# Moving the wide passes of one engine of a two-layer graph kernel to three other engines

## The chip, the cores and the metric

The kernel runs on one core of a Trainium2 chip. The metric is the device time of one execution in microseconds (us). The engines are TensorE (PE, with its weight loads as PEld), VectorE (DVE), ScalarE (ACT), GpSimd (POOL) and SyncE (SP); each works its own instruction queue in order and waits on semaphores for the others.

## The reference

A graph with N = 4096 nodes and 128 features, `adj` of 0 and 1 with one entry in 256 set:

```python
h = maximum(layernorm(x), 0)
g = h @ W0.T;  s_i = g @ a1;  s_j = g @ a2
e = leaky_relu(s_i[:, None] + s_j[None, :], 0.2)
x = x + softmax(where(adj > 0, e, -9e15), axis=1) @ g       # layer 0
h = maximum(layernorm(x), 0)
x = x + relu(((adj * adj) @ h) @ W1 + b1)                   # layer 1
```

A row of `adj` with no entry set gets equal weights, so its output is the mean of all nodes' features.

## The kernel before

Nodes lie in 32 blocks of 128 (one per row of partitions); `x` holds them all in SBUF. Destinations are worked in eight groups of 512. For each group, the sources go in eight chunks of four blocks. Layer 0 never forms the softmax: exp of a leaky sum is, for each sign of s_i + s_j, a product of a source factor and a destination factor. So every source block's features are kept twice, scaled by two source factors (`XA`, `XB`), and the adjacency of a chunk is split by sign into `pos` and `neg`. Each scaled feature is stored as two float16 halves, a high part and the rest.

**Group 0, the stage that the change touches most.** The centred and clipped features `hc` are made by ScalarE from `x` and the means (L404); `rs` is each node's inverse deviation, made by GpSimd (L267). `Gs` holds, per node, source factor times `rs`. For each of 16 pieces m (chunk c, sign k), GpSimd multiplies 512 columns of `hc` by `Gs` into a ring `hf` of four buffers (`scaled_f`, L289; the first piece is made by VectorE, L725), ScalarE rounds it into the high half (`high_of_f`, L465), and VectorE subtracts to get the low half (`low_of_f`, L630). For each chunk, ScalarE makes three and VectorE one of four comparison keys (`keys`, L430 and L621), and VectorE makes `pos` by an and (`split_pos`, L642) and `neg` by an exclusive or (`split_neg`, L649). `key`, `pos` and `neg` have two buffers each, so a split waits until PE has done the chunk before the last. PE then runs 48 matmuls (`chunk`, L895 to L899; the first chunk in its own order, L910 and L919). The order of VectorE's queue in group 0 is written out by hand:

```python
for c in range(NCH - 1):
    keys(0, c + 1, c + 1)
    low_of_f(2 * c + 2)
    split_pos(0, c + 1, c + 1)
    low_of_f(2 * c + 3)
    split_neg(0, c + 1, c + 1)
```

**The node sum.** The mean feature (`lone`) needs the sum of `hc * rs` over all nodes. GpSimd scales and adds, 512 columns at a time (`sum_hn`, L278 to L283), and PE sums over partitions in group 0 behind chunk 6 (L944). Between its early steps PE runs matmuls on constants (`warm`, L818).

**Scores.** s_i of the first twelve blocks comes from PE (`cols`) and is turned into rows for groups 0 to 2 (`row`, L845). The other twenty blocks' s_i is made late, by GpSimd, with one product over 2560 columns and a tree of seven additions (`late_scores`, L336 and L341), after all feature halves are made. Then they are transposed (L771), sent to DRAM and read back broadcast (L375, L378) for groups 3 to 7. The steps on `et` (`e_args`) give the destination factors `Es`.

**Groups 1 to 7.** The halves are ready, so a chunk is keys, split and matmuls. PE turns (`turn`, L926, behind chunk 1) and projects (`project`, L932, behind chunk 2) the finished group before; VectorE gathers it, adds the residual behind chunk 4 and makes statistics; GpSimd makes deviations; ScalarE normalises for layer 1. GpSimd also issues the loads of the adjacency, 256 KB each (L295): group 1's between the scalings of group 0, group 2's behind the late scores. Layer 1 follows from about 309 us (L978).

Of the kernel before, what the change touches and what calls it, by code (L numbers as in the profile page):

```python
# [44 lines left out]
P = 128  # L45
# [23 lines left out]
HF = 4  # L69
NT = 3  # L70
KACT = 3
WARM = 4
SUMS_EARLY = 3
# [20 lines left out]
def gat_sum_kernel(nc, x_in, adj_in, w0_in, w0t_in, a_in, w1_in, b1_in, out, s_dram):  # L94
    with ExitStack() as ctx:
        def sb(name, shape, dt):
            return ctx.enter_context(nc.sbuf_tensor(name, shape, dt))
# [35 lines left out]
        sj_raw = sb("sj_raw", [P, NJ], F32)  # L133
        s_cols = sb("s_cols", [P, 2 * NJ], F32)
# [26 lines left out]
        hf = work[:, 0:HF * IG]  # L161
        hT = work[:, 0:NT * IG]
        hn4 = work[:, HF * IG:(HF + 1) * IG]
        hsum = work[:, (HF + 1) * IG:(HF + 2) * IG]
        products = work[:, (HF + 2) * IG:]

# [5 lines left out]
        def sems(names):  # L172
            return [sem(n) for n in names.split()]
# [18 lines left out]
        si_added, si_late, si_squared, row_sent, row_here = sems("si_added si_late si_squared row_sent row_here")  # L192
# [6 lines left out]
        hf_first, hf_made, xab_high, xab_made = sems("hf_first hf_made xab_high xab_made")  # L199

        hn4_made, hsum_made, lone_summed, lone_made = sems("hn4_made hsum_made lone_summed lone_made")
# [49 lines left out]
        def _(pool):  # L251
# [17 lines left out]
            def four(t, c):  # L269
                return t[:, c * IG:(c + 1) * IG].rearrange("p (b f) -> p b f", f=F)  # L270

            def spread(t, o):
                return t[:, o:o + NB].unsqueeze(2).to_broadcast([P, NB, F])

            def sum_hn(c):
                pool.wait_ge(hc_made, c + 1)
                if c == 0:
                    p.tensor_tensor(four(hsum, 0), four(hc, 0), spread(rs, 0), ALU.mult).then_inc(hsum_made, 1)  # L278
                    return
                pool.wait_ge(hsum_made, c)  # L280
                p.tensor_tensor(four(hn4, 0), four(hc, c), spread(rs, c * NB), ALU.mult).then_inc(hn4_made, 1)
                pool.wait_ge(hn4_made, c)
                p.tensor_tensor(hsum, hsum, hn4, ALU.add).then_inc(hsum_made, 1)  # L283

            def scaled_f(m):
                c, k = divmod(m, 2)
                if m >= HF:
                    pool.wait_ge(xab_made, m - HF + 1)
                p.tensor_tensor(four(hf, m % HF), four(hc, c), spread(Gs, k * NJ + c * NB),  # L289
                                ALU.mult).then_inc(hf_made, 1)  # L290

# [39 lines left out]
            def late_scores():  # L331
                k = NJ - early
                pool.wait_ge(lone_summed, 1)
                pool.wait_ge(xab_made, 2 * NCH)
                prod = work[:, 0:k * F].rearrange("p (b f) -> p b f", f=F)
                p.tensor_tensor(prod, hc[:, early * F:].rearrange("p (b f) -> p b f", f=F),  # L336
                                wa[:, 0:F].unsqueeze(1).to_broadcast([P, k, F]), ALU.mult).then_inc(si_added, 1)
                half_of, n = F // 2, 1
                while half_of >= 1:
                    pool.wait_ge(si_added, n)  # L340
                    p.tensor_tensor(prod[:, :, 0:half_of], prod[:, :, 0:half_of], prod[:, :, half_of:2 * half_of],  # L341
                                    ALU.add).then_inc(si_added, 1)
                    half_of, n = half_of // 2, n + 1
                pool.wait_ge(si_added, n)
                p.tensor_tensor(s_cols[:, early:NJ], prod[:, :, 0], rs[:, early:], ALU.mult).then_inc(si_late, 1)

# [6 lines left out]
            for c in range(SUMS_EARLY):  # L353
                sum_hn(c)
            pool.wait_ge(g_made, 1)
            for m in range(1, HF):
                scaled_f(m)
            for m in range(HF, 2 * NCH):
                if m % 2 == 0 and m // 2 >= SUMS_EARLY:
                    sum_hn(m // 2)  # L360
                scaled_f(m)
                if m < HF + NCH:
                    load_adj(1, (m - HF,))
# [3 lines left out]
            late_scores()  # L367
            load_adj(2, range(NCH))
            pool.wait_ge(si_late, 1)
            e_args(early, NJ)  # L370
            deviations(0)
# [6 lines left out]
            pool.dma_start(s_row[:, NT * IG:], s_dram[NT * IG:].partition_broadcast(P)).then_inc(row_here, 16)  # L378
            for g in range(1, KEEP - 1):
                load_adj(g + 2, range(NCH))  # L380
                deviations(g)
# [13 lines left out]
        def _(act):  # L395
# [63 lines left out]
            def high_of_f(m):  # L459
                c, k = divmod(m, 2)  # L460
                if m == 0:
                    act.wait_ge(hf_first, 1)
                else:
                    act.wait_ge(hf_made, m)
                a((XA, XB)[k][:, c * NB:(c + 1) * NB, 0, 0:F],  # L465
                  hf[:, (m % HF) * IG:(m % HF + 1) * IG].rearrange("p (b f) -> p b f", f=F),
                  ACT.Copy).then_inc(xab_high, 1)
# [11 lines left out]
            for k, X in enumerate((XA, XB)):  # L479
                a(X[:, :, 0, F], Fs[:, k * NJ:(k + 1) * NJ], ACT.Copy, scale=SC).then_inc(f_high, 1)  # L480
            act.wait_ge(si_turned, 2)
            a(s_turned[:, :], aux[0][0:early, 0:P], ACT.Copy).then_inc(s_turned_made, 1)
            high_of_f(0)
# [34 lines left out]
            next_group(1)  # L518
            group(1)
            act.wait_ge(e_steps, 10)  # L520
            made_e(early, NJ)
            act.wait_ge(e_made, 2)
            for g in range(2, NG):
                if g == NT:
                    act.wait_ge(row_here, 16)
                next_group(g)
                group(g)
# [13 lines left out]
        def _(dve):  # L541
# [84 lines left out]
            def low_of_f(m):  # L626
                c, k = divmod(m, 2)
                X = (XA, XB)[k]
                dve.wait_ge(xab_high, m + 1)
                v.tensor_tensor(X[:, c * NB:(c + 1) * NB, 1, 0:F],  # L630
                                hf[:, (m % HF) * IG:(m % HF + 1) * IG].rearrange("p (b f) -> p b f", f=F),
                                X[:, c * NB:(c + 1) * NB, 0, 0:F], ALU.subtract).then_inc(xab_made, 1)
# [70 lines left out]
            def low_normal(g):  # L703
                dve.wait_ge(act_high, g + 1)
                for b in range(NB):
# [18 lines left out]
            dve.wait_ge(g_made, 1)  # L724
            v.tensor_tensor(hf[:, 0:IG].rearrange("p (b f) -> p b f", f=F),  # L725
                            hc[:, 0:IG].rearrange("p (b f) -> p b f", f=F),
                            Gs[:, 0:NB].unsqueeze(2).to_broadcast([P, NB, F]), ALU.mult).then_inc(hf_first, 1)
# [19 lines left out]
            v.tensor_copy(lone[:, 0:F], aux[1][:, P:2 * P]).then_inc(lone_made, 1)  # L747

            def group(g, late=False):
                t = g * NCH  # L750
                keys(g, 1, t + 1)
                split(g, 0, t, late)
                gather(g - 1, [0])
                gather(g - 1, [1])
                gather(g - 1, [2, 3])
                split(g, 1, t + 1, late)
                complete(g - 1)
                for c in range(2, NCH):
                    keys(g, c, t + c)
                    if c == NCH - 1 and not (isinstance(g, int) and g == NG - 1):  # L760
                        if not isinstance(g, int):
                            dve.wait_ge(row_here, 16)
                        keys(g + 1, 0, t + NCH)
                    split(g, c, t + c, late)
                    if c == 4:
                        residual(g - 1)
                    if c == 6:
                        low_normal(g - 1)
                    if c == 3 and isinstance(g, int) and g == 1:
                        dve.wait_ge(si_late, 1)  # L770
                        v.transpose(si_squares[:, :], s_cols[:, 0:NJ]).then_inc(si_squared, 1)  # L771
# [37 lines left out]
        def _(pe):  # L809
# [6 lines left out]
            def warm(n):  # L816
                for _ in range(n):
                    mm(aux[3][:, P:2 * P], ones[:, :], ones[:, :], start=True, stop=True, skip_group_check=True)  # L818
# [45 lines left out]
            warm(WARM)  # L864
# [7 lines left out]
            warm(WARM + 2)  # L872
            pe.wait_ge(s_turned_made, 2)
            row(1)
            warm(WARM)
# [62 lines left out]
            for c in range(1, NCH):  # L938
                chunk(0, c, c)
                if c == 6:  # L940
                    pe.wait_ge(hsum_made, NG)
                    pe.wait_ge(row_made, 2)
                    for b in range(NB):
                        last = mm(aux[1][:, P:2 * P], ones[:, :], hsum[:, b * F:(b + 1) * F], start=(b == 0),  # L944
                                  stop=(b == NB - 1), skip_group_check=True)
                    last.then_inc(lone_summed, 1)
# [91 lines left out]
```

## Time and profile before

| | |
|---|---|
| median of 3 runs | 431.06 us (429.89 to 432.43) |
| profiled execution: its time, its span | 432.55 us, 430.7 us |
| PE busy | 395.2 us, 92% |
| DVE busy | 248.0 us, 58% |
| ACT busy | 191.4 us, 44% |
| POOL busy | 128.6 us, 30% |

The span is what the profiler saw of the engines' work; the execution's time is 1.85 us longer. A busy share is an average over stages: in the first 95 us VectorE and GpSimd are busy nearly throughout and PE is not, and behind that PE is.

### The profile page before, as it was taken

How to read it: one execution, taken by the hardware profiler on the slowest of the kernel's cores; microseconds unless marked ns; L12 is line 12 of the kernel's file. 1: busy time of each engine (PE TensorE's matmuls, PEld its weight loads, DVE VectorE, ACT ScalarE, POOL GpSimd, SP SyncE). 2: the span in 40 equal slices, each digit the busy share in tenths (PEclk: the TensorE clock that was granted, in tenths of full speed). 3: DMA queues.
4: the chain of work that ended last, by engine and by line, in shares of the span. 5: the costliest groups of instructions: out<-in, count | busy, mean ns of one | idle time of the engine just before them, and what ended most of it. 6: DMA issues, size and time to landing. Idle time of an engine off the chain costs nothing.

```text
span 430.7 us, 9752 instructions
## 1 busy us (share of the span) xinstructions
PE 395.2 (92%) x3978; PEld 322.2 (75%) x3978; DVE 248.0 (58%) x636; ACT 191.4 (44%) x376; POOL 128.6 (30%) x180
## 2 busy tenths in 40 slices
PE   3868687579999999999999999999999999999997
PEld 3757576469989989989999999999754555544586
DVE  6899998876677677675776767677421111101111
ACT  4756455335665665675685585575120100000000
POOL 4989995891611402302012113001033100000000
PEclk9996988959999999999999999999999999999999
DMA  7987850039799990990065975700019998000000
GB/s 222 105 88 67 82 50 2 2 36 108 106 149 107 91 108 9 94 101 0 3 60 50 96 63 51 69 0 0 1 9 106 107 139 105 26 0 24 26 26 24
DMA packets 15126, 27.04 MB, mean 63 GB/s; under 512 B 1920, under 2 KB 2816, under 8 KB 14976
## 3 DMA queue, kind: packets, MB, share of 16 engines
q0 software_dynamic: 11792, 22.30, 52.0%
q1 hardware_dynamic: 3024, 4.39, 3.0%
q8 instruction: 12, 0.20, 0.2%
q10 hardware_dynamic: 288, 0.07, 0.1%
q14 instruction: 10, 0.08, 0.1%
HBM read 87.56 MB, written 2.11 MB: 208 GB/s over the span
## 4 chain that ended last, share of the span: by engine, by line
PE 75%; DVE 13%; issue 4%; ACT 4%; POOL 2%; DMA 1%; DVEq 0%; SPq 0%
PE aux L978 26%; PE acc L895 22%; PE acc L899 12%; PE acc L897 11%; DVE pos L642 4%; DVE key L621 3%; DVE neg L649 3%; ACT key L430 2%; PE acc L963 2%; PE aux L932 2%; DVE XAB L630 1%; POOL rs L267 1%; DMA x<-x_dram 1%; PE aux L926 1%; POOL M L295 1%
## 5 line engine op out<-in xcount | busy, mean ns | idle before, releaser
L895 PE MATMUL acc<-XAB,pos 128*128 128x258 f16 x1008 | 236.9, 278 | 20.3 <-DVE neg L649 11.9
L899 PE MATMUL acc<-XAB,neg 128*128 128x129 f16 x1008 | 228.1, 226 | 0.0
L897 PE MATMUL acc<-XAB,neg 128*128 128x129 f16 x1008 | 225.1, 223 | 0.0
L430 ACT ACTIVATE key<-s_now,bsj 128x512 fp8e4<-128x512 f32 x192 | 123.0, 710 | 35.5 <-DVE neg L649 32.6
L895 PEld LDWEIGHTS acc<-XAB,pos 128*128 128x128 fp8e4 x1008 | 102.6, 102 | 22.2 <-issue 11.7
L899 PEld LDWEIGHTS acc<-XAB,neg 128*128 128x128 fp8e4 x1008 | 100.4, 100 | 14.5
L897 PEld LDWEIGHTS acc<-XAB,neg 128*128 128x128 fp8e4 x1008 | 99.5, 99 | 0.2
L642 DVE TENSOR_TENSOR pos<-M,key 128x512 uint32<-128x512 uint32 x64 | 53.1, 829 | 57.7 <-PE acc L899 48.1
L978 PE MATMUL aux<-M,h 128*128 128x512 fp8e4 x384 | 84.2, 379 | 0.0
L978 PEld LDWEIGHTS aux<-M,h 128*128 128x128 f16 x384 | 37.6, 98 | 43.5
L799 DVE TENSOR_TENSOR tt<-acc,b 128x128 f32<-128x128 f32 x32 | 7.3, 284 | 90.6 <-PE acc L963 90.6
L537 ACT ACTIVATE uT<-aux 128x512 f32<-128x512 f32 (+2 forms) x10 | 5.1, 512 | 99.4 <-PE aux L978 92.1
L295 POOL DMA_DIRECT2D M<-adj_dram x64 | 35.4, 574 | 44.7 <-DVE neg L649 44.7
L649 DVE TENSOR_TENSOR neg<-M,pos 128x512 uint32<-128x512 uint32 x64 | 46.2, 723 | 1.9
L306 POOL TENSOR_SCALAR gve<-gmv 128x4 f32<-128x4 f32 x8 | 2.5, 313 | 133.5 <-DVE gmv L700 133.5
L621 DVE TENSOR_SCALAR key<-s_row,nsj 128x512 uint8 (+1 forms) x64 | 40.0, 632 | 0.0
L436 ACT ACTIVATE u<-acc,Es 128x129 f32<-128x129 f32 x32 | 11.8, 369 | 39.3 <-PE acc L899 39.3
L978 PE MATMUL aux<-XAB,h 128*128 128x128 fp8e4 (+2 forms) x256 | 28.8, 272 | 0.0
L978 PEld LDWEIGHTS aux<-XAB,h 128*128 128x128 f16 x256 | 19.9, 98 | 8.3
L446 ACT ACTIVATE tt<-x,gnm 128x128 f32<-128x128 f32 x32 | 10.2, 389 | 28.4 <-POOL grs L309 28.4
L630 DVE TENSOR_TENSOR XAB<-M,XAB 128x512 f16<-128x512 f32 x16 | 21.7, 1358 | 0.0
L289 POOL TENSOR_TENSOR M<-M,Gs 128x512 f32<-128x512 f32 x15 | 20.7, 1387 | 2.5 <-DVE XAB L630 2.0
(107 smaller groups left out, 309.8 us busy)
## 6 DMA issues: line engine op xcount, KB each, us to landing
M<-adj_dram POOLq DMA_DIRECT2D x64, 256.0 KB, 7.5
XAB<-adj_dram POOLq DMA_DIRECT2D x16, 256.0 KB, 18.9
x<-x_dram SPq DMA_DIRECT2D x8, 256.0 KB, 4.8
out_dram<-x SPq DMA_DIRECT2D x7, 256.0 KB, 2.0
s_row<-s_dram POOLq DMA_DIRECT2D x1, 1280.0 KB, 7.0
out_dram<-x SPq DMA_DIRECT2D x1, 128.0 KB, 1.8
out_dram<-x SPq DMA_DIRECT2D x2, 64.0 KB, 1.5
w<-w_dram ACTq DMA_DIRECT2D x1, 64.0 KB, 4.0
```

What stands on the lines that cost most here:

```text
L289: p.tensor_tensor(four(hf, m % HF), four(hc, c), spread(Gs, k * NJ + c * NB), ALU.mult).then_inc(hf_made, 1)
L295: pool.dma_start(to[:, c * CH:(c + 1) * CH].bitcast(F8), adj_in[g * P:(g + 1) * P, c * CH:(c + 1) * CH]).then_inc(adj_here[c], 16)
L430: last = a(key[:, o + k * IG:o + (k + 1) * IG].bitcast(F8), s_now[:, :], ACT.Relu, bias=bsj[:, j:j + 1], scale=BIG, saturate=False)
L436: a(u[:, b * W:(b + 1) * W], acc[b][:, 0:W], ACT.Copy, scale=Es[:, ds(g * NB + b, 1)]).then_inc(u_high, 1)
L621: last = v.tensor_scalar(key[:, o + k * IG:o + (k + 1) * IG], s_row[:, ds(g * IG, IG)], nsj[:, j:j + 1], float(KEY), ALU.is_gt, ALU.mult)
L630: v.tensor_tensor(X[:, c * NB:(c + 1) * NB, 1, 0:F], hf[:, (m % HF) * IG:(m % HF + 1) * IG].rearrange("p (b f) -> p b f", f=F), X[:, c * N ...
L642: v.tensor_tensor(pos[:, o:o + CH].bitcast(U32), m, key[:, o:o + CH].bitcast(U32), ALU.bitwise_and).then_inc(pos_made, 1)
L649: v.tensor_tensor(neg[:, o:o + CH].bitcast(U32), m, pos[:, o:o + CH].bitcast(U32), ALU.bitwise_xor).then_inc(neg_made, 1)
L895: mm(acc[b][:, 0:2 * W], dp, XA[:, j, :, :].rearrange("p k w -> p (k w)"), start=first, stop=end, skip_group_check=True)
L897: mm(acc[b][:, 2 * W:3 * W], dn, XB[:, j, 0, :], start=False, stop=False, skip_group_check=True)
L899: last = mm(acc[b][:, 2 * W:3 * W], dn, XB[:, j, 1, :], start=False, stop=end, skip_group_check=True)
L978: last = mm(aux[r % 4][:, 0:nb * P], h2[:, (2 * j + k) * F:(2 * j + k + 1) * F], src[:, j * IG + b0 * P:j * IG + (b0 + nb) * P].bitcast(F8 ...
```

## The change

GpSimd keeps only narrow passes and the issuing of loads. `scaled_f`, its ring `hf`, `sum_hn` on GpSimd, GpSimd's `late_scores` and `warm` go. ScalarE writes each high half directly from `hc`, four passes of 128 columns with a column of `Gs` as scale. VectorE writes each low half as `hc * Gs - high`, again four passes. PE sums the nodes by 32 matmuls, with a column of `rs` spread as the stationary operand, in four places of its queue. VectorE makes the twenty late scores by multiply-and-reduce, five in each of chunks 2 to 5 of group 1, and scales them at chunk 6. The loads of groups 1 and 2 are issued in one run after the first narrow passes on `et`; `deviations(0)` moves ahead of the wait for the late scores; ScalarE's second `made_e` moves from behind group 1 to the head of group 3.

```diff
 # GpSimd
             p.tensor_scalar(rsc[:, :], rs[:, :], SC, 0.0, ALU.mult, ALU.add).then_inc(rsc_made, 1)
-            for c in range(SUMS_EARLY):
-                sum_hn(c)
-            pool.wait_ge(g_made, 1)
-            for m in range(1, HF):
-                scaled_f(m)
-            for m in range(HF, 2 * NCH):
-                if m % 2 == 0 and m // 2 >= SUMS_EARLY:
-                    sum_hn(m // 2)
-                scaled_f(m)
-                if m < HF + NCH:
-                    load_adj(1, (m - HF,))
             pool.wait_ge(less_max, 1)
             pool.wait_ge(si_made, 2)
             e_args(0, early)
-            late_scores()
+            load_adj(1, range(NCH))
             load_adj(2, range(NCH))
+            deviations(0)
             pool.wait_ge(si_late, 1)
             e_args(early, NJ)
-            deviations(0)
 # ScalarE
             def high_of_f(m):
                 c, k = divmod(m, 2)
-                if m == 0:
-                    act.wait_ge(hf_first, 1)
-                else:
-                    act.wait_ge(hf_made, m)
-                a((XA, XB)[k][:, c * NB:(c + 1) * NB, 0, 0:F],
-                  hf[:, (m % HF) * IG:(m % HF + 1) * IG].rearrange("p (b f) -> p b f", f=F),
-                  ACT.Copy).then_inc(xab_high, 1)
+                for j in range(c * NB, (c + 1) * NB):
+                    last = a((XA, XB)[k][:, j, 0, 0:F], hc[:, j * F:(j + 1) * F], ACT.Copy,
+                             scale=Gs[:, k * NJ + j:k * NJ + j + 1])
+                last.then_inc(xab_high, 1)
+            act.wait_ge(g_made, 1)
+            high_of_f(0)
             act.wait_ge(si_turned, 2)
             a(s_turned[:, :], aux[0][0:early, 0:P], ACT.Copy).then_inc(s_turned_made, 1)
-            high_of_f(0)
             high_of_f(1)
 # VectorE
                 dve.wait_ge(xab_high, m + 1)
-                v.tensor_tensor(X[:, c * NB:(c + 1) * NB, 1, 0:F],
-                                hf[:, (m % HF) * IG:(m % HF + 1) * IG].rearrange("p (b f) -> p b f", f=F),
-                                X[:, c * NB:(c + 1) * NB, 0, 0:F], ALU.subtract).then_inc(xab_made, 1)
+                for j in range(c * NB, (c + 1) * NB):
+                    last = v.scalar_tensor_tensor(X[:, j, 1, 0:F], hc[:, j * F:(j + 1) * F],
+                                                  Gs[:, k * NJ + j:k * NJ + j + 1], X[:, j, 0, 0:F],
+                                                  ALU.mult, ALU.subtract)
+                last.then_inc(xab_made, 1)
+            def late_scores(k):
+                for j in range(early + k * LATE, early + (k + 1) * LATE):
+                    last = v.tensor_tensor_reduce(
+                        out=products[:, (j - early) % QB * F:((j - early) % QB + 1) * F],
+                        in0=hc[:, j * F:(j + 1) * F],
+                        in1=wa[:, 0:F], scale=1.0, scalar=0.0, op0=ALU.mult, op1=ALU.add,
+                        accum_out=si_raw[:, j:j + 1])
+                last.then_inc(si_scored, 1)
...
-                    if c == 3 and isinstance(g, int) and g == 1:
+                    if isinstance(g, int) and g == 1 and 2 <= c < 6:
+                        late_scores(c - 2)
+                    if isinstance(g, int) and g == 1 and c == 6:
+                        dve.wait_ge(si_scored, 4)
+                        v.tensor_tensor(s_cols[:, early:NJ], si_raw[:, early:NJ], rs[:, early:NJ],
+                                        ALU.mult).then_inc(si_late, 1)
                         dve.wait_ge(si_late, 1)
                         v.transpose(si_squares[:, :], s_cols[:, 0:NJ]).then_inc(si_squared, 1)
 # TensorE (SUMS = (8, 16, 24))
+            def sum_hn(lo, hi):
+                for j in range(lo, hi):
+                    last = mm(aux[3][:, 0:F], rs[:, j:j + 1].to_broadcast([P, P]), hc[:, j * F:(j + 1) * F],
+                              start=(j == 0), stop=(j == NJ - 1), skip_group_check=True)
+                if hi == NJ:
+                    last.then_inc(lone_summed, 1)
             cols(2)
-            warm(WARM)
+            pe.wait_ge(hc_made, 2)
+            pe.wait_ge(x_devs, 1)
+            sum_hn(0, SUMS[0])
             pe.wait_ge(smax_made, 1)
...
-            warm(WARM + 2)
+            pe.wait_ge(hc_made, NG)
+            pe.wait_ge(x_devs, XQ)
+            sum_hn(SUMS[0], SUMS[1])
             pe.wait_ge(s_turned_made, 2)
             row(1)
-            warm(WARM)
+            sum_hn(SUMS[1], SUMS[2])
...
                 chunk(0, c, c)
-                if c == 6:
-                    pe.wait_ge(hsum_made, NG)
-                    pe.wait_ge(row_made, 2)
-                    for b in range(NB):
-                        last = mm(aux[1][:, P:2 * P], ones[:, :], hsum[:, b * F:(b + 1) * F], start=(b == 0),
-                                  stop=(b == NB - 1), skip_group_check=True)
-                    last.then_inc(lone_summed, 1)
+                if c <= 4:
+                    sum_hn(SUMS[2] + 2 * (c - 1), SUMS[2] + 2 * c)
```

## Rows read from the trace of the kernel before

**Rows 1.** Timeline of PE: start us, us, engine, line, tiles; `turn`, groups 1 to 3.

```profile
99.26 0.60 PE L926 MATMUL aux<-ident,u 128*128 128x128 f32 x4
...
130.26 0.60 PE L926 MATMUL aux<-ident,u 128*128 128x128 f32 x4
...
161.25 0.60 PE L926 MATMUL aux<-ident,u 128*128 128x128 f32 x4
```

**Rows 2.** Timeline of PE: the last matmuls of group 0, chunk 7.

```profile
80.41 0.22 PE L899 MATMUL acc<-XAB,neg 128*128 128x129 f16 x1
...
80.64 0.22 PE L899 MATMUL acc<-XAB,neg 128*128 128x129 f16 x1
```

**Rows 3.** Timeline of VectorE in group 0: one chunk (one `low_of_f` left out).

```profile
53.38 0.68 DVE L649 TENSOR_TENSOR neg<-M,pos 128x512 uint32<-128x512 uint32 x1
53.98 1.26 DVE L621 TENSOR_SCALAR key<-s_row,nsj 128x512 uint8<-128x512 f32 x1
55.16 1.97 DVE L630 TENSOR_TENSOR XAB<-M,XAB 128x512 f16<-128x512 f32 x1
57.05 1.75 DVE L642 TENSOR_TENSOR pos<-M,key 128x512 uint32<-128x512 uint32 x1
...
60.17 0.68 DVE L649 TENSOR_TENSOR neg<-M,pos 128x512 uint32<-128x512 uint32 x1
```

**Rows 4.** Timeline of GpSimd in the same chunk.

```profile
56.65 1.61 POOL L283 TENSOR_TENSOR M<-M 128x512 f32<-128x512 f32 x1
```

**Rows 5.** Timelines of GpSimd and of VectorE at the border to group 1.

```profile
77.33 5.60 POOL L336 TENSOR_TENSOR M<-M,wa 128x2560 f32<-128x2560 f32 x1 [6.01 <-PE aux L944]
...
77.49 5.72 DVE L621 TENSOR_SCALAR key<-s_row,nsj 128x512 uint8<-128x512 f32 x1
```

**Rows 6.** Table by windows: length, busy time (instructions) by engine, PEclk, DMA share, GB/s.

```profile
30.00:32.00 2.00, 0.17 (x2) 0.14 (x2) 2.00 (x4) 1.59 (x3) 1.25 (x3) 0.58 0.23 23
...
42.00:44.00 2.00, 2.00 (x17) 1.68 (x15) 2.00 (x2) 1.88 (x4) 1.92 (x2) 0.51 1.05 102
44.00:46.00 2.00, 1.79 (x24) 1.52 (x22) 2.00 (x2) 0.00 (x0) 2.00 (x2) 1.00 1.07 99
```

**Rows 7.** Timelines of VectorE and GpSimd where GpSimd makes no wide pass.

```profile
15.16 0.29 DVE L574 CUSTOM_DVE_ANT_0 M<-M,wa 128x128 f32<-128x128 f32 x1
...
113.22 1.13 DVE L706 SCALAR_TENSOR_TENSOR h<-tt,grs,h 128x128 f16<-128x128 f32 x4
...
115.88 4.25 POOL L295 DMA_DIRECT2D M<-adj_dram  x8
...
116.85 0.48 DVE L621 TENSOR_SCALAR key<-s_row,nsj 128x512 uint8 x1
```

**Rows 8.** Timeline of ScalarE: first Exp, copies, scaled halves of layer 1, keys.

```profile
25.59 0.23 ACT L476 ACTIVATE Fs<-et 128x32 f32<-128x32 f32 x1 [0.40 <-DVE et L718]
...
25.97 0.48 ACT L480 ACTIVATE XAB<-Fs 128x32 f16<-128x32 f32 x2
...
33.41 0.57 ACT L492 ACTIVATE s_row<-aux 128x512 f32<-128x512 f32 x1
...
111.47 1.28 ACT L451 ACTIVATE h<-tt,grs 128x128 f16<-128x128 f32 x4
112.65 1.93 ACT L430 ACTIVATE key<-s_now,bsj 128x512 fp8e4<-128x512 f32 x3
114.49 0.22 ACT L456 ACTIVATE Es<-et 128x40 f32<-128x40 f32 x1
```

**Rows 9.** Timeline of PE ahead of group 0: fp32 matmuls.

```profile
20.17 2.06 PE L818 MATMUL aux<-ones 128*128 128x128 f32 x8
23.09 0.80 PE L867 MATMUL aux<-tt,ones 128*128 128x128 f32 x2 [0.87 <-DVE tt L612]
...
27.81 1.16 PE L818 MATMUL aux<-ones 128*128 128x128 f32 x8
```

**Rows 10.** Timeline of VectorE ahead of group 0: the first key pass.

```profile
23.32 1.30 DVE L621 TENSOR_SCALAR key<-s_row,nsj 128x512 uint8<-128x512 f32 x1
```

More of the change, by code:

```diff
@@ L68 @@
 HB = NJ // XH
-HF = 4
 NT = 3
 KACT = 3
-WARM = 4
-SUMS_EARLY = 3
+SUMS = (8, 16, 24)
+LATE = (NJ - NT * NB) // 4
 BIG = 2.0 ** 90
@@ L133, in gat_sum_kernel @@
         sj_raw = sb("sj_raw", [P, NJ], F32)
+        si_raw = sb("si_raw", [P, NJ], F32)
         s_cols = sb("s_cols", [P, 2 * NJ], F32)
@@ L160, in gat_sum_kernel @@
         work = M[:, (SLOTS - 2) * NJ * IG:(SLOTS - 1) * NJ * IG].bitcast(F32)
-        hf = work[:, 0:HF * IG]
         hT = work[:, 0:NT * IG]
-        hn4 = work[:, HF * IG:(HF + 1) * IG]
-        hsum = work[:, (HF + 1) * IG:(HF + 2) * IG]
-        products = work[:, (HF + 2) * IG:]
+        products = work[:, NT * IG:NT * IG + QB * F]
         acc = [ps(f"acc{b}") for b in range(NB)]
@@ L190, in gat_sum_kernel @@
             "si_made si_turned s_turned_made row_summed row_made")
-        si_added, si_late, si_squared, row_sent, row_here = sems("si_added si_late si_squared row_sent row_here")
+        si_scored, si_late, si_squared, row_sent, row_here = sems("si_scored si_late si_squared row_sent row_here")
         dve_steps, sj_made, smax_made, smax_spread, less_max = sems(
@@ L197, in gat_sum_kernel @@
         f_made, rsc_made, g_made, f_high, f_cols = sems("f_made rsc_made g_made f_high f_cols")
-        hf_first, hf_made, xab_high, xab_made = sems("hf_first hf_made xab_high xab_made")
-        hn4_made, hsum_made, lone_summed, lone_made = sems("hn4_made hsum_made lone_summed lone_made")
+        xab_high, xab_made = sems("xab_high xab_made")
+        lone_summed, lone_made = sems("lone_summed lone_made")
         e_steps, e_made = sems("e_steps e_made")
@@ L267, in x_deviations @@
                 p.tensor_tensor(rs[:, r], ve[:, r], half[:, :], ALU.pow).then_inc(x_devs, 1)
[L269 to L290, printed above, removed]
             def load(g, c, n, to):
@@ L329, in e_args @@
                 e_step(p.tensor_scalar(d, d, 1.0, 0.0, ALU.mult, ALU.min))
[L331 to L345, printed above, removed]
             early = NT * NB
@@ L378, in _ @@
             pool.dma_start(s_row[:, NT * IG:], s_dram[NT * IG:].partition_broadcast(P)).then_inc(row_here, 16)
+            pool.wait_ge(lone_summed, 1)
             for g in range(1, KEEP - 1):
@@ L517, in _ @@
             act.wait_ge(row_made, NT)
[L518 to L523, printed above, removed]
+            for g in range(1, NG):
                 if g == NT:
+                    act.wait_ge(e_steps, 10)
+                    made_e(early, NJ)
+                    act.wait_ge(e_made, 2)
                     act.wait_ge(row_here, 16)
@@ L723, in _ @@
                             rsc[:, :].unsqueeze(1).to_broadcast([P, 2, NJ]), ALU.mult).then_inc(g_made, 1)
[L724 to L727, printed above, removed]
             split_pos(0, 0, 0)
@@ L746, in _ @@
             dve.wait_ge(lone_summed, 1)
-            v.tensor_copy(lone[:, 0:F], aux[1][:, P:2 * P]).then_inc(lone_made, 1)
+            v.tensor_copy(lone[:, 0:F], aux[3][:, 0:F]).then_inc(lone_made, 1)
             def group(g, late=False):
@@ L814, in _ @@
             pe.reg_mov(banks_due, 1)
-            def warm(n):
-                for _ in range(n):
-                    mm(aux[3][:, P:2 * P], ones[:, :], ones[:, :], start=True, stop=True, skip_group_check=True)
+            def sum_hn(lo, hi):
[4 more added lines that the diff above has]
+                    last.then_inc(lone_summed, 1)
             pe.wait_ge(a_spread, 2)
```

## The prediction

> **What bounds the kernel now.** I read the page first: TensorE (PE) is busy for nine tenths of the span, but the rows of tenths have holes before 95 us and none worth having after. So the second reading is PE's own rhythm, the transposes of `turn` (L926), issued once in every destination group behind its second chunk. From group 1 on they are 31.0 us apart [rows 1]; the rest of the kernel is set by PE, and no part of the edit reaches it. The first `turn` comes at 99.26. PE ended group 0 at 80.64 + 0.22 = 80.86 [rows 2], so group 1's first two chunks took 18.4 us. One chunk is 16 steps of 0.228 us, 3.65 us [rows 2]; two would be 7.3. About 11 us are lost there, and group 0, from the first Exp at 25.59 [rows 8] to 80.86, takes 55 us, for eight chunks that PE could do in 29.
>
> Third, VectorE in group 0: one chunk lasts from the end of one `split_neg` to that of the next, 60.17 − 53.38 = 6.8 us, without a gap: a key pass 1.26, two `low_of_f`, a `split_pos` 1.75, a `split_neg` 0.68 [rows 3]. The form of 0.68 us appears there as 1.97 and 1.75. GpSimd's timeline beside it says why: an add of 512 columns runs from 56.65 for 1.61 us, and the `split_pos` that starts at 57.05 ends at 58.80, about its own free length behind it [rows 4]. The two engines take turns. VectorE's chain, stretched by GpSimd, is the bound of group 0.
>
> Fourth, the border: GpSimd's one multiply of 2560 columns in `late_scores` runs from 77.33 for 5.60 us, and VectorE's key pass from 77.49 takes 5.72; half a microsecond of work holds the first split of group 1 [rows 5]. Last, the clock: granted 0.58 in 30 to 32, where PE worked 0.17 us, and again 0.51 in 42 to 44 although PE worked without a break, back at 1.00 in 44 to 46 [rows 6]; PE idled, fell to 1.2 GHz, and came back to 2.4 GHz only behind unbroken work.
>
> **The change, part by part.** *GpSimd's passes go* (15 scalings, 15 for the node sum, the tree of `late_scores`). What they cost is what they did to VectorE, so I price VectorE alone: the key 0.48 beside GpSimd's load issues, a 512-wide pass 0.68, as `split_neg` has it [rows 3, 7]. GpSimd keeps small passes and 16 load issues (groups 1 and 2), now in one run after `less_max`. For these the row is 0.48 for a key pass at 116.85, inside a run of eight issues that lasts 4.25 from 115.88 [rows 7]: no stretch, so I add nothing. The Trainium skill, page "SBUF — State Buffer", section "Who interferes with whom", says a tensor_scalar in its two-port mode and GpSimd's descriptor writing shut each other out; by it a key pass could wait for one issue in each of the three chunks that the 16 issues span, an estimate of at most 2 us instead of 0, and the trace does not agree at 116.85.
>
> *Feature halves on ScalarE.* A `high_of_f` becomes four 128-wide passes with a column scale. The trace has this form at L451: four from 111.47 until the keys begin at 112.65, 0.295 each. Three keys take 112.65 to 114.49, 1.84 [rows 8]. A chunk needs 8 × 0.295 + 1.84 = 4.2 us, and waits for no other engine's scaling any more.
>
> *Feature halves on VectorE.* `low_of_f` becomes four scalar_tensor_tensor, the form of L706: 1.13 for four [rows 7]. A chunk: 2 × 1.13 + 0.48 + 2 × 0.68 = 4.1, less the overlap of neighbours; I take 3.8. By itself this is more than two free 512-wide passes (1.36 us), and affordable only because GpSimd is gone. ScalarE, with 4.2, is the next bound of group 0.
>
> *Node sums on PE.* 32 fp32 matmuls. The trace counts two instructions for one fp32 matmul (`warm(4)` shows x8), 0.26 us each at 20.17 and 0.145 each at 27.81 [rows 9]. The first eight stand ahead of the matmul that spreads the maximum, and the path goes through it: 16 × 0.145 to 16 × 0.26 is 2.3 to 4.1 us, so it starts at 22.5 to 24.3 instead of 23.09 [rows 9]. Then 0.80 for it and about 0.6 for the maximum, subtraction and hand-overs; before, the key pass of 1.30 at 23.32 stood in that way too [rows 10]. The first Exp, at 25.59 before [rows 8], comes between 23.9 and 25.7. PE was still slow there in the row, so I take 25.5: nothing gained. The second and third eight replace ten `warm` matmuls and fill PE's wait for the first features. The last eight, two behind each of chunks 1 to 4, add 4 × 0.145 = 0.6 to a chunk of 3.65: 4.2, level with ScalarE. The eight instructions of L944 go.
>
> *Sum of group 0,* from the first Exp, along ScalarE's queue: Exps and two column copies, 25.59 to 25.97 plus 0.48, 0.9; 64 slices × 0.295, 18.9; seven key triples, 12.9; two row copies of 0.57 and one narrower copy, taken as 1.4 together [rows 8]. That gives 34.1. Behind the last keys come `split_pos`, one `low_of_f` and `split_neg` on VectorE, 2.4, and PE's last chunk, 3.65: 40.2 us. Group 0 ends at 25.5 + 40.2 = 65.7.
>
> *Border.* ScalarE makes group 1's first keys while VectorE and PE finish chunk 7, as at every later border, so I give it what two chunks need, 7.3 us, and 0.1. The first `turn` comes at 73.2 instead of 99.26.
>
> *Late scores on VectorE.* Twenty tensor_tensor_reduce, five in each of chunks 2 to 5 of group 1, at most 0.29 each [rows 7]: 1.45 per chunk beside 1.8 us of key and splits, under PE's 3.65. Only chunk 4 has the residual as well; there the splits have a chunk's lead from the two buffers, and I cost it at nothing. Without that cover it is up to 5.8 us. Scores come later than before, at chunk 6, but their row is read at group 3, more than a group later. GpSimd's `deviations(0)` moves ahead of the wait for the scores, so normalisation of group 0 does not queue behind it; the load of group 3 does, and has group 2's 31 us.
>
> *Sum.* 99.26 − 73.2 = 26.1 us. The profiled execution took 432.55 (span 430.7); 432.55 − 26.1 = 406.5. That execution stands 1.5 above the median of 431.06, so I forecast **405 us**.
>
> **The rivals.** (1) *Clock up and down in group 0.* PE still pauses some tenths of a microsecond in most chunks. At 0.51 a chunk takes about 7.3, 3.1 over ScalarE's period; half of the seven chunks would add 11 us: 416. For it: the row at 42 to 44. Against: there PE had idled far longer before, and the pauses left are short. The Trainium skill, "TensorE: Matmul & The Clock Gate", section "A second HAM failure mode: psum-queue depth-cycling", tells of frequent micro-idles making the clock swing. The trace so far shows falls only behind long idles. Chance 0.10.
> (2) *VectorE stays stretched.* GpSimd's load issues and small passes could hold it as the wide ones did; then group 0 keeps near its 6.8 us a chunk, and only the border's 11 us are won: 420. Against: 0.48 at 116.85. Chance 0.05.
> (3) *VectorE cannot hide the late scores:* up to 5.8 us, 411. Chance 0.12.
> (4) *Slower.* PE at 1.2 GHz from its first chunk through group 1: each chunk 3.65 dearer than at full clock, so from 26.1 / 3.65, eight such chunks, the gain is eaten, and all fifteen would give about 455. It asks that full work should not bring the clock back; at 44 it did come back [rows 6]. Chance 0.02.
> (5) *No effect:* some other wait, as of the loads issued later, keeps the first `turn` near 99. Group 1's data is issued near 28 us and needed near 63, so 0.01.
> My forecast has 0.70.
>
> **How the numbers follow.** Below: the first eight sums at the fast rate (−1.6), PE instead of ScalarE as group 0's pace (about −2), and the runs' own scatter of about 1.2: 400. Above: late scores in full (+5.8), a half-clock stretch at the first chunk (+2.7), scatter 1.4: 415. 400 to 415 holds the forecast, rival 3, and a third of rival 1, about 0.85. A measurement here tells 0.5% (2.2 us) from no change. Faster 0.97: the forecast and rivals 1 to 3; within 0.5% 0.01, rival 5; slower 0.02, rival 4.
>
> **What would show it.** The first `turn` near 73, and 31 us between later ones; 4.2 us from one `split_neg` to the next in group 0 with VectorE idle for ScalarE's keys; `split_pos` at 0.68 throughout; first Exp at 24 to 26; granted clock 1.00 from the first chunk on; no wait of PE over half a microsecond in group 1, chunks 4 to 6. Wrong it would be if `split_pos` still takes over 1 us (rival 2), if the clock row falls below 1.00 past 35 us (1, 4), or if PE waits for `split_neg` in group 1 (3).

## The result, and the profile after

The changed kernel takes 405.83 us (median of four runs, 405.60 to 406.14) against 430.5 for the kernel before beside it: ratio 0.9425, 95% interval 0.9399 to 0.9451. Timed a second time on another occasion it came to 405.60, ratio 0.9403 (0.9381 to 0.9426). The forecast was 405, 400 to 415.

The profiled execution has a span of 404.1 against 430.7, 26.6 less. The first `turn`, PE's transposes behind group 1's second chunk, says where, as in [rows 1]; timeline of PE, start us, us:

```profile
72.68 0.60 PE L889 MATMUL aux<-ident,u 128*128 128x128 f32 x4
...
103.67 0.60 PE L889 MATMUL aux<-ident,u 128*128 128x128 f32 x4
```

It comes at 72.68 instead of 99.26, 26.58 us earlier, and the next follows after 31.0 again. The whole gain lies ahead of it.

VectorE in group 0, one chunk, to be held against [rows 3]:

```profile
48.12 0.68 DVE L604 TENSOR_TENSOR neg<-M,pos 128x512 uint32<-128x512 uint32 x1
48.72 0.48 DVE L565 TENSOR_SCALAR key<-s_row,nsj 128x512 uint8<-128x512 f32 x1
49.12 1.14 DVE L575 SCALAR_TENSOR_TENSOR XAB<-M,Gs,XAB 128x128 f16<-128x128 f32 x4
50.63 0.69 DVE L597 TENSOR_TENSOR pos<-M,key 128x512 uint32<-128x512 uint32 x1 [0.38 <-issue]
51.24 1.13 DVE L575 SCALAR_TENSOR_TENSOR XAB<-M,Gs,XAB 128x128 f16<-128x128 f32 x4
52.29 0.68 DVE L604 TENSOR_TENSOR neg<-M,pos 128x512 uint32<-128x512 uint32 x1
```

52.29 − 48.12 = 4.17 us instead of 6.8, every pass at its free length, and 0.38 us of idle time. What VectorE waits for is ScalarE, whose queue has no gap:

```profile
25.39 0.23 ACT L421 ACTIVATE Fs<-et 128x32 f32<-128x32 f32 x1 [1.06 <-DVE et L673]
...
48.61 1.93 ACT L378 ACTIVATE key<-s_now,bsj 128x512 fp8e4<-128x512 f32 x3
50.45 2.43 ACT L410 ACTIVATE XAB<-M,Gs 128x128 f16<-128x128 f32 x8
52.79 1.93 ACT L378 ACTIVATE key<-s_now,bsj 128x512 fp8e4<-128x512 f32 x3
...
65.22 0.37 ACT L384 ACTIVATE u<-acc,Es 128x129 f32<-128x129 f32 x1 [0.54 <-PE acc L862]
```

Keys begin at 48.61 and again at 52.79: 4.18 us. The last row waits for PE's last block of group 0, so that group ends at 65.2, against 80.86 [rows 2].

PE ahead of group 0 and at its first chunk, beside [rows 9]; then its waits from 20 us to the end of layer 0 (total us, times, longest), and the clock in the windows of [rows 6]:

```profile
20.80 3.72 PE L774 MATMUL aux<-M,rs 128*128 128x128 f32 x16
24.36 0.39 PE L828 MATMUL aux<-tt,ones 128*128 128x128 f32 x2
...
30.57 1.95 PE L873 MATMUL acc<-XAB,pos 128*128 128x258 f16 x16
```

```profile
PE acc L858 <- DVE neg L604: 4.0, 11, 0.5
```

```profile
30.00:32.00 2.00, 2.00 (x20) 1.82 (x19) 1.67 (x6) 2.00 (x6) 1.28 (x3) 1.00 1.06 107
...
44.00:46.00 2.00, 1.64 (x21) 1.38 (x21) 2.00 (x7) 2.00 (x5) 0.53 (x1) 1.00 1.04 104
```

The eleven pauses for `split_neg` are 0.5 us at most, 4.0 together, and PE keeps 2.4 GHz from its first chunk on.

### The profile page after: what moved, and what is told of

The parts are those of the page before. It is cut to its first block, busy times and chain, and to the rows that moved or that the text cites. A ratio compares the mean times of both kernels' runs of the same rounds, so it can differ in the third digit from the quotient of the medians.

```text
span 404.1 us, 9898 instructions
## 1 busy us (share of the span) xinstructions
PE 387.0 (96%) x4006; PEld 317.3 (79%) x4006; DVE 223.5 (55%) x724; ACT 199.7 (49%) x424; POOL 74.5 (18%) x141
## 4 chain that ended last, share of the span: by engine, by line
PE 79%; ACT 12%; DVE 4%; POOL 2%; issue 1%; DMA 1%; DVEq 0%; SPq 0%
PE aux L936 27%; PE acc L858 22%; PE acc L862 12%; PE acc L860 11%; ACT key L378 6%; ACT XAB L410 5%; PE acc L921 2%; PE aux L895 2%; DVE pos L597 1%; DVE neg L604 1%; DMA x<-x_dram 1%; PE aux L774 1%; PE aux L889 1%; POOL rs L264 1%; ACT u L384 1%
## 5 line engine op out<-in xcount | busy, mean ns | idle before, releaser
L858 PE MATMUL acc<-XAB,pos 128*128 128x258 f16 x1008 | 229.6, 273 | 4.0 <-DVE neg L604 4.0
L862 PE MATMUL acc<-XAB,neg 128*128 128x129 f16 x1008 | 224.7, 223 | 0.0
L860 PE MATMUL acc<-XAB,neg 128*128 128x129 f16 x1008 | 221.5, 220 | 0.0
L862 PEld LDWEIGHTS acc<-XAB,neg 128*128 128x128 fp8e4 x1008 | 98.4, 98 | 12.5
L858 PEld LDWEIGHTS acc<-XAB,pos 128*128 128x128 fp8e4 x1008 | 100.7, 100 | 6.0 <-issue 3.6
L860 PEld LDWEIGHTS acc<-XAB,neg 128*128 128x128 fp8e4 x1008 | 97.6, 97 | 0.2
L597 DVE TENSOR_TENSOR pos<-M,key 128x512 uint32<-128x512 uint32 x64 | 44.3, 692 | 54.4 <-PE acc L862 40.6
L604 DVE TENSOR_TENSOR neg<-M,pos 128x512 uint32<-128x512 uint32 x64 | 44.2, 691 | 1.9
L565 DVE TENSOR_SCALAR key<-s_row,nsj 128x512 uint8 (+1 forms) x64 | 29.8, 474 | 0.0
L410 ACT ACTIVATE XAB<-M,Gs 128x128 f16<-128x128 f32 x64 | 19.5, 385 | 0.0
L575 DVE SCALAR_TENSOR_TENSOR XAB<-M,Gs,XAB 128x128 f16<-128x128 f32 x64 | 18.2, 348 | 0.4 <-ACT XAB L410 0.4
```

The costliest lines, as they stand in the source:

```text
L410: last = a((XA, XB)[k][:, j, 0, 0:F], hc[:, j * F:(j + 1) * F], ACT.Copy, scale=Gs[:, k * NJ + j:k * NJ + j + 1])
L565: last = v.tensor_scalar(key[:, o + k * IG:o + (k + 1) * IG], s_row[:, ds(g * IG, IG)], nsj[:, j:j + 1], float(KEY), ALU.is_gt, ALU.mult)
L575: last = v.scalar_tensor_tensor(X[:, j, 1, 0:F], hc[:, j * F:(j + 1) * F], Gs[:, k * NJ + j:k * NJ + j + 1], X[:, j, 0, 0:F], ALU.mult, AL ...
L597: v.tensor_tensor(pos[:, o:o + CH].bitcast(U32), m, key[:, o:o + CH].bitcast(U32), ALU.bitwise_and).then_inc(pos_made, 1)
L604: v.tensor_tensor(neg[:, o:o + CH].bitcast(U32), m, pos[:, o:o + CH].bitcast(U32), ALU.bitwise_xor).then_inc(neg_made, 1)
L858: mm(acc[b][:, 0:2 * W], dp, XA[:, j, :, :].rearrange("p k w -> p (k w)"), start=first, stop=end, skip_group_check=True)
```

## The experiments

Two theories were to be told apart. *Sharing:* GpSimd's wide passes held VectorE up by themselves. *Supply:* everybody waited for GpSimd's scalings, and the wait is what went. Runs without an interval below are one execution each, beside 432.43 us for the kernel before on that chip (the halves alone beside 431.38, a median).

**Passes that nobody waits for.**

```diff
             e_args(0, early)
-            load_adj(1, range(NCH))
+            for c in range(NCH):
+                load_adj(1, (c,))
+                for k in range(4):
+                    pool.wait_ge(echoed, 4 * c + k)          # not for the first
+                    if k < 3:
+                        ins = p.tensor_tensor(four((spare, total)[k % 2], 0), four(hc, c),
+                                              spread(rs, c * NB), ALU.mult)
+                    else:
+                        ins = p.tensor_tensor(total, total, spare, ALU.add)
+                    ins.then_inc(echoed, 1)
```

> The changed kernel, and GpSimd again makes four passes of 512 columns beside every chunk of group 0 (three multiplies of the centred features, one add), into spare columns that nobody reads or waits for. Sharing theory (wide GpSimd passes stretch VectorE): the chunk period of group 0 goes from 4.2 to between 6.5 and 8 us, split_pos and the low halves last well over their 0.69 and 0.28 us, and the time comes to 420 to 435. Rival, supply theory (before, everybody waited for GpSimd's scalings, and it is the wait that went): no engine waits for these passes, so period and time stay, 404 to 408.

It took 433.81 us: the whole gain is gone. Its timelines of VectorE and GpSimd in group 0, and VectorE after the last wide pass:

```profile
48.35 0.68 DVE L622 TENSOR_TENSOR neg<-M,pos 128x512 uint32<-128x512 uint32 x1
48.83 3.39 POOL L328 TENSOR_TENSOR M<-M,rs 128x512 f32<-128x512 f32 x3
48.95 1.26 DVE L583 TENSOR_SCALAR key<-s_row,nsj 128x512 uint8<-128x512 f32 x1
50.13 5.21 DVE L593 SCALAR_TENSOR_TENSOR XAB<-M,Gs,XAB 128x128 f16<-128x128 f32 x4
52.30 1.27 POOL L330 TENSOR_TENSOR M<-M 128x512 f32<-128x512 f32 x1
...
54.13 3.83 POOL L328 TENSOR_TENSOR M<-M,rs 128x512 f32<-128x512 f32 x3
55.27 0.68 DVE L615 TENSOR_TENSOR pos<-M,key 128x512 uint32<-128x512 uint32 x1
55.87 5.20 DVE L593 SCALAR_TENSOR_TENSOR XAB<-M,Gs,XAB 128x128 f16<-128x128 f32 x4
58.04 1.26 POOL L330 TENSOR_TENSOR M<-M 128x512 f32<-128x512 f32 x1
...
59.85 3.89 POOL L328 TENSOR_TENSOR M<-M,rs 128x512 f32<-128x512 f32 x3
60.99 0.68 DVE L622 TENSOR_TENSOR neg<-M,pos 128x512 uint32<-128x512 uint32 x1
...
78.36 1.14 DVE L593 SCALAR_TENSOR_TENSOR XAB<-M,Gs,XAB 128x128 f16<-128x128 f32 x4
```

Four slices take 5.2 us beside the passes and 1.14 when they have ended: each slice waits for about one whole GpSimd pass. The time fell in the range of the sharing theory, but two of its details missed. The chunk took 60.99 − 48.35 = 12.6 us where I had expected 6.5 to 8, and the splits, which were to last well over 0.69 us, kept 0.68. I had counted four GpSimd passes to a chunk, but nothing ties these passes to VectorE's chunks: nine of them ran in this one (from 48.83 three, 52.30, 54.13 three, 58.04, 59.85 the first of three), and nine VectorE instructions were held, the key and the eight slices. Undisturbed, the chunk's passes take 4.17 − 0.38 = 3.8 us, so each GpSimd pass cost VectorE (12.6 − 3.8) / 9, about 1 us. No engine waited for a result of these passes: the stretch by itself is enough to lose the whole gain. Whether it also set the pace of the kernel before, the runs with one part at a time show.

**Passes that only write.** Same place, `p.memset(spare, float(k + 1))` over 1536 columns, four per chunk.

> The changed kernel, and GpSimd fills 1536 spare columns four times beside every chunk of group 0: passes that only write. If any GpSimd pass stretches VectorE, the outcome is that of the echo that reads: 415 or more. If it takes a GpSimd pass that reads SBUF to hold VectorE's two-input passes, split_pos stays at 0.69 and the low halves at 0.28 each, only the key pass may grow from 0.48 to about 1.3; that is at most 0.8 us a chunk against 0.4 us of VectorE's idle time there, so 405 to 409.

It took 407.80 us.

```profile
52.62 1.68 DVE L572 TENSOR_SCALAR key<-s_row,nsj 128x512 uint8<-128x512 f32 x1
...
52.62 5.87 POOL L320 MEMSET M<- 128x1536 f32 x4
...
54.22 1.12 DVE L582 SCALAR_TENSOR_TENSOR XAB<-M,Gs,XAB 128x128 f16<-128x128 f32 x4
55.26 0.68 DVE L604 TENSOR_TENSOR pos<-M,key 128x512 uint32<-128x512 uint32 x1
```

Fills of 1.46 us leave the slices at 1.12 and `split_pos` at 0.68; only the key pass grows, here from 0.48 to 1.68. What holds a two-input pass is a GpSimd pass that reads. The Trainium skill, page "SBUF — State Buffer", section "Who interferes with whom", says the same: a Vector instruction with two SBUF inputs contends with a GpSimd instruction that reads SBUF, not with one that only writes. Both runs agree with it, 5.2 against 1.12 us.

**One part at a time.** Late scores alone back on GpSimd:

```diff
-            load_adj(2, range(NCH))
-            deviations(0)
+            load_adj(2, range(NCH))
+            late_scores()          # GpSimd's, as before; VectorE's five per chunk go
+            deviations(0)
```

> The changed kernel with the late scores alone back on GpSimd, at the place of before (behind the last feature half). Border theory: key pass and first splits of group 1 are stretched to some 5.7, 3.4 and 1.9 us again, PE stands still for about 8 us, the clock falls, the first turn comes 9 to 12 us later: 414 to 418. Rival: with GpSimd's queue free since 55 us and VectorE ahead, the border hides it: under 409.

415.86 us. VectorE at the border, and PE's longest wait:

```profile
60.27 5.83 DVE L582 TENSOR_SCALAR key<-s_row,nsj 128x512 uint8<-128x512 f32 x1
...
66.22 2.90 DVE L582 TENSOR_SCALAR key<-s_row,nsj 128x512 uint8<-128x512 f32 x1
69.04 2.01 DVE L605 TENSOR_TENSOR pos<-M,key 128x512 uint32<-128x512 uint32 x1
```

```profile
PE acc L861 <- DVE u L628: 8.9, 1, 8.9
```

The border of [rows 5] is back, 10 us of it; behind the wait PE worked at a granted clock of 0.50 until 76 us.

Node sums alone moved to PE, all else as before:

```diff
-            for c in range(SUMS_EARLY):
-                sum_hn(c)
...
-                if m % 2 == 0 and m // 2 >= SUMS_EARLY:
-                    sum_hn(m // 2)
 # and on PE the change's sum_hn in place of warm and of the matmuls on hsum
```

> The kernel before with one part of the change alone: the node sums on PE. GpSimd keeps two scalings per chunk and the late scores. Sharing theory: GpSimd's passes per chunk fall from 5.5 to 2.9 us, the stretch of VectorE's chunk from 4.0 to about 2.1, period 4.9; the border keeps its 11 us: 415 to 419. Supply theory: GpSimd needs 3.5 us per chunk, so the period falls to PE's 4.2: 410 to 413.

416.09 us. VectorE's chunk:

```profile
44.94 0.68 DVE L635 TENSOR_TENSOR neg<-M,pos 128x512 uint32<-128x512 uint32 x1
45.54 1.26 DVE L607 TENSOR_SCALAR key<-s_row,nsj 128x512 uint8<-128x512 f32 x1
46.72 0.68 DVE L616 TENSOR_TENSOR XAB<-M,XAB 128x512 f16<-128x512 f32 x1
...
47.92 1.52 DVE L616 TENSOR_TENSOR XAB<-M,XAB 128x512 f16<-128x512 f32 x1
49.37 0.68 DVE L635 TENSOR_TENSOR neg<-M,pos 128x512 uint32<-128x512 uint32 x1
```

It lasts 4.43 us, still without a gap: two passes stretched by the two scalings that are left. From 57.38, when the scalings have ended, a chunk takes 2.82, so each scaling cost VectorE (4.43 − 2.82) / 2 = 0.8 us; by the same chunk, the four wide passes of [rows 3] cost (6.79 − 2.82) / 4 = 1.0 us each. The time lies in the range of sharing (415 to 419) and above that of supply (410 to 413), though the period lies between the theories' 4.9 and 4.2. And here GpSimd waits for VectorE:

```profile
51.91 1.42 POOL L279 TENSOR_TENSOR M<-M,Gs 128x512 f32<-128x512 f32 x1 [0.97 <-DVE XAB L616]
```

Feature halves alone moved, sums and late scores left on GpSimd (`scaled_f` goes, `high_of_f` and `low_of_f` as in the change, GpSimd's sums behind its first loads):

> The kernel before with the feature halves alone written from the centred features by ScalarE and VectorE; GpSimd keeps the node sums and the late scores and nobody waits for the sums until the end of group 0. Sharing theory, by the echo's trace: beside GpSimd's sums a set of four low halves takes about 5 us instead of 1.1, so the first two or three chunks of group 0 last 10 to 13 us, the rest 4.2, and the border costs its 10 us: 420 to 430. Supply theory: group 0 at ScalarE's pace of 4.2 throughout, only the border is left: 415 to 417.

426.10 us. VectorE while GpSimd still sums, and later:

```profile
33.29 4.31 DVE L617 SCALAR_TENSOR_TENSOR XAB<-M,Gs,XAB 128x128 f16<-128x128 f32 x4
...
37.92 4.38 DVE L617 SCALAR_TENSOR_TENSOR XAB<-M,Gs,XAB 128x128 f16<-128x128 f32 x4
...
47.56 1.13 DVE L617 SCALAR_TENSOR_TENSOR XAB<-M,Gs,XAB 128x128 f16<-128x128 f32 x4
```

While GpSimd sums, a set of four slices pays for about three of its passes, 4.3 − 1.1 = 3.2 us. One chunk took 44.88 − 32.69 = 12.2 us, where two or three of 10 to 13 were expected. PE got its work late, ran it at a granted clock of 0.50 from 46 to 50 us, and was busy without a break from 46 us to the end of group 0: what the first chunks lost was not made up. The time is in the range of sharing (420 to 430), 9 us above that of supply (415 to 417), although nobody waits for the sums until the end of group 0. With the border of 10 us still in it, the move gains 5 us when it is made first. And the halves put back alone, with sums on PE and late scores on VectorE:

> The changed kernel with the feature halves alone as before: GpSimd scales 512 columns into the ring of four, ScalarE rounds, VectorE subtracts; node sums stay on PE, late scores on VectorE. The earlier runs put the node sums at about 15 us, the late scores at 10 and, by their difference (416.09 against 415.86), the halves at nothing. Theory now (two free-standing prices, and the halves' move trades 4.4 us of a VectorE chunk still held by two scalings for 4.2 of ScalarE): 405.5 to 407.5. Rival (the halves' move carries the gain, as it takes GpSimd out of the loop): 410 or more.

406.66 us (ratio 0.9447, 0.9425 to 0.9468), about 1 us over the changed kernel's 405.60 and 405.83, with intervals that overlap. So of the 25 us, taken in this order, the node sums carry some 15 (from 431 to 416), the late scores 10, and the move that fills most of the diff, made last, about 1, not clear of noise. The shares hang on the order, as the 5 us of that move alone show.

**What is left.** Two shifts and a removal on the changed kernel, to see whether the path is where I had put it.

> The changed kernel without the first 24 of the 32 node-sum matmuls on PE (the mean feature is then the sum of eight blocks; it enters no row that has a neighbour). Theory: the eight ahead of the spread of the maximum cost about 1.1 us (ScalarE's first key pass ends at 24.3 and the first Exp now starts at 25.4), the other sixteen cost nothing and keep the clock up. So the first Exp comes near 24.3, but PE idles ahead of the first chunk and the clock falls there to half; ScalarE's pace hides most of it: 404 to 406.5. Rival: the sums are dead weight on the path, 3 us or more: under 403.

> The changed kernel with the first four sums moved into PE's idle time ahead of the first row matmuls; four are left ahead of the spread of the maximum. Theory (the path to the first Exp goes through these sums): the spread starts 1.5 to 2 us earlier, the first Exp is then held by ScalarE's first key pass at 24.3, 1.1 us earlier than now, and all of group 0 with it: 404.7. Rival: ScalarE's pace or the row matmuls moved back take it: 405.5 to 406.5.

```diff
             pe.wait_ge(s_turned_made, 1)          # ahead of it: sum_hn(0, 4)
             row(0)
...
-            sum_hn(0, SUMS[0])
+            sum_hn(4, SUMS[0])
```

> The changed kernel; in chunks 2, 4 and 6 of group 0 ScalarE makes two keys and VectorE two. Theory (ScalarE's queue is the pace of group 0): each of the three takes 0.61 off ScalarE and puts 0.41 on VectorE, which idles 0.4 a chunk: 1 to 1.8 us gained: 404 to 404.8. Rival: VectorE or PE is level with it and nothing is gained: 405.5 to 406.2.

```diff
 # ScalarE
-                keys(c + 1)
+                keys(c + 1, KACT - c % 2)
 # VectorE
-                keys(0, c + 1, c + 1)
+                keys(0, c + 1, c + 1, KACT - c % 2)
```

> Both of the moves, sums earlier and keys shared. If they act on the same queue one behind the other, the gains add: 402.8 to 404. If PE with its sums behind chunks 1 to 4 becomes the pace, less than the sum: 404 to 405.

> The changed kernel itself, timed beside the kernel before once more, as the yardstick for the three variants that gained: 405 to 406.5. If it came to 404 here, the gains of the variants with sums moved or keys shared would be the chip's and not theirs.

| kernel | us | ratio to before (95%) | row copy to first `turn` |
|---|---|---|---|
| changed | 405.83 | 0.9425 (0.9399 to 0.9451) | 72.68 − 20.23 = 52.4 |
| changed, again | 405.60 | 0.9403 (0.9381 to 0.9426) | 72.90 − 20.19 = 52.7 |
| without 24 sums | 404.26 | 0.9366 (0.9344 to 0.9388) | 70.77 − 19.50 = 51.3 |
| sums earlier | 404.04 | 0.9365 (0.9343 to 0.9388) | 70.69 − 19.42 = 51.3 |
| keys shared | 404.11 | 0.9365 (0.9342 to 0.9387) | 70.73 − 19.96 = 50.8 |
| both | 402.43 | 0.9326 (0.9304 to 0.9349) | 69.07 − 19.50 = 49.6 |

The last column counts from ScalarE's first row copy, because the input's arrival moved it by up to 0.8 us between profiled executions. Inside a trace the shifts gain 1.1 and 1.6, and together 2.8, about their sum (0.3 more each by the second profile of the changed kernel): first Exp and ScalarE's queue lie one behind the other on the path. The version with both, 402.43, is faster than the kernel before and the changed one, whose intervals it does not touch:

```profile
19.50 0.58 ACT L415 ACTIVATE s_row<-aux 128x512 f32<-128x512 f32 x1
...
23.52 0.21 ACT L421 ACTIVATE Fs<-et 128x32 f32<-128x32 f32 x1
```

```profile
69.07 0.60 PE L890 MATMUL aux<-ident,u 128*128 128x128 f32 x4
```

The kernel without 24 sums, whose mean feature is the sum of eight blocks alone, gains as much as the one with sums earlier, though its PE starts the first chunk slowly:

```profile
27.76 3.62 PE L870 MATMUL acc<-XAB,pos 128*128 128x258 f16 x16
```

3.62 us against 1.95 after: the sums do keep PE fast, but nothing hangs on it; ScalarE's pace hides the slow start.

## Why the prediction held, point by point, and where it did not

- **VectorE held by GpSimd.** Right, and shown by the passes that nobody waits for and by the runs with one part alone. Pass lengths after are those that were read from [rows 3] and [rows 7]: 0.48, 0.69, 1.13.
- **ScalarE's pace, 4.2 us.** Measured 4.17. Group 0 from the first Exp to its end: 65.2 − 25.39 = 39.8, forecast 40.2. Sharing keys moved it, so it was the pace.
- **First Exp near 25.5.** Measured 25.39, close by luck. The sixteen instructions ahead of the maximum took 3.72 us, within the 2.3 to 4.1 and near its slow end, and the matmul behind them 0.39 instead of the 0.80 that I had put in; the input came 0.64 us later in this execution (row copy at 20.23; before 19.59). Counted from the row copy, the first Exp came 0.8 us earlier than before (0.6 in the second profile), where I had said nothing gained: two errors cancelled.
- **Border.** First `turn` 7.5 us behind group 0's end; forecast 7.4. Late scores cost PE nothing: it waits for `split_neg` once in group 1, 0.25 us at 69.06, before the first of them at 72.24.
- **The load issues: this step missed.** I had them in one run, over within three chunks. They ran so:

```profile
27.41 3.86 POOL L269 DMA_DIRECT2D M<-adj_dram  x7
32.62 0.53 POOL L269 DMA_DIRECT2D M<-adj_dram  x1 [1.34 <-DMA M<-adj_dram]
...
52.28 0.53 POOL L269 DMA_DIRECT2D M<-adj_dram  x1 [1.91 <-DMA M<-adj_dram]
```

  From the eighth on, they wait for transfers under way, up to 52.8 us: `load` waits until the same piece of the group before has landed, and I had read past that wait. It cost nothing, since group 2's data is needed 40 us later. The three key passes that overlap an issue (30.14, 35.24, 39.89) stand at 0.48 too, so the up to 2 us weighed there did not come about. The issue itself may have paid once: the one at 35.08, around the second of these keys, took 0.77 instead of 0.53:

```profile
35.08 0.77 POOL L269 DMA_DIRECT2D M<-adj_dram  x1 [1.93 <-DMA M<-adj_dram]
35.24 0.48 DVE L565 TENSOR_SCALAR key<-s_row,nsj 128x512 uint8<-128x512 f32 x1
```
- **The clock.** 1.00 from the first chunk; rival 1 did not occur. PE had eleven short pauses and its clock did not swing. The Trainium skill, page "TensorE: Matmul & The Clock Gate", section "A second HAM failure mode: psum-queue depth-cycling", tells of frequent micro-idles that make the clock swing; this trace, with its pauses up to 0.5 us, does not agree.
- **Which part earns it.** The sum credited group 0's gain to the edit as one. Taken apart, the node sums earn it, and the halves, moved last, trade a VectorE chunk of 4.43 for a ScalarE chunk of 4.17. I had called the 128-wide slices affordable only because GpSimd is gone; that was too strong, as the halves alone gained 5 us beside GpSimd's sums, and the run with the halves back shows that they were hardly needed.
- **Two sums as written.** 65.7 + 7.4 is 73.1 and not 73.2; and in rival 4 fifteen chunks at 3.65 over 405 would be 460, not 455. Neither moves the forecast.

## What to carry to other kernels

When two engines stretch each other's passes, ask of each pass taken away what it did to the other engine, not what it took itself; and price the stretch per pass of the engine that is to be relieved. Here, in the chunks counted, each wide reading pass of GpSimd held one VectorE instruction, for 0.8 to 1.0 us, with 512 columns or with 128. Then split the edit, and mind the order: the part with the longest diff was worth 1 of 25 us as the last step, and 5 as the first. Behind a bound removed, read the next engine's queue for its length per chunk, and shift the piece that two queues share.

## What the runs showed of the hardware that was not expected

- A slice of 128 columns paid as much as a whole pass: 0.28 us alone and 1.3 beside reading GpSimd passes, against 0.68 and 1.5 to 2.0 for 512 columns. So four slices can be held four times where the whole pass is held once. Beside fills a slice stayed at 0.28.
- In the kernel without 24 sums the table of windows gives a granted clock of 1.00 for 28 to 30 us, while 258 columns took 3.62 / 16 = 0.226 us, the pace of 1.2 GHz: the kernel before took 3.60 us for the same sixteen at a granted clock of 0.50. The durations of a known form tell more there than the granted clock.

```profile
28.00:30.00 2.00, 2.00 (x11) 1.42 (x10) 1.77 (x7) 2.00 (x6) 0.66 (x2) 1.00 1.03 103
```
